# Second attention: the residual add of the output projection moves behind the parts of minus the maximum

## What was changed

VectorE's add of the previous batch's projection goes from behind the maximum of step position 5 (ahead of the parts of minus the maximum) to behind the maximum of position 6 (H - AHEAD = 6), so behind the parts. TensorE's turn of the parts of batch b waits in addition until the add of batch b - 2 has been made, since the turned parts lie in the bank of the projection.

```diff
@@ step3 of VectorE
                     if later and k == 1:
                         norm_o(b - 1)
-                    if later and k == 5:
-                        x4(b - 1)
                     if later and k == 10:
                         stats4(b - 1)
                     if later and k == 11:
@@
                     if k == H - AHEAD - 1 and (not isinstance(b, int) or b < B - 1):
                         parts_m(b + 1)
+                    if later and k == H - AHEAD:
+                        x4(b - 1)
@@ TensorE
             def turn_m(b):
                 pe.wait_ge(minus_max_parts_made, b + 1)
+                if not isinstance(b, int) or b >= 2:
+                    pe.wait_ge(x_after_attn2, b - 1)
                 pe.transpose(M3, npart[:, :], identb[0:L, 0:L]).then_inc(minus_max_turned, 1)
```

## What the kernel has to compute

```python
def _L1_xattn_ref(x, latents, w_q, w_kv, w_out, b_out):   # x: the context, latents: normed rows
    q = latents @ w_q.T
    k, v = jnp.split(x @ w_kv.T, 2, axis=-1)               # 16 heads of 16
    attn = jax.nn.softmax(jnp.einsum('blhd,bshd->bhls', q, k) * SCALE, axis=-1)
    out = jnp.einsum('bhls,bshd->blhd', attn, v).reshape(B, L, DIM)
    return out @ w_out.T + b_out
...
x = x + _L0_xattn_ref(_layernorm(x), ctx_1024, ...)
x = x + _L0_ffn_ref(_layernorm(x), ...)
x = x + _L1_xattn_ref(ctx_1024, _layernorm(x), ...)        # the change acts here
x = x + _L1_ffn_ref(_layernorm(x), ...)
```

## Baseline

| | before |
|---|---|
| median of 3 runs | 1241.8 us |
| profiled execution | 1241.97 us |
| its span | 1240.2 us |
| TensorE matmuls busy | 1072.6 us (86%) |
| VectorE busy | 874.3 us (70%) |
| ScalarE busy | 530.4 us (43%) |
| GpSimd busy | 514.5 us (41%) |
| granted TensorE clock, mean | 0.957 |
| maxima, L1326 | 512 times, 247.2 us busy |
| score products for the maxima, L1802 | 512 times, 164.0 us busy, 15.7 us idle before them |

### Its profile

How to read it: one execution, slowest core, us unless ns; L and a number is a source line. 1 busy time by engine, 2 the same in 40 slices (tenths; PEclk the granted TensorE clock), 3 DMA queues, 4 the chain that set the end, 5 groups by cost and what they waited for, 6 DMA issues and landing times.

```text
span 1240.2 us, 30762 instructions
## 1 busy us (share of the span) xinstructions
PE 1072.6 (86%) x9231; PEld 774.4 (62%) x9234; DVE 874.3 (70%) x2318; ACT 530.4 (43%) x953; POOL 514.5 (41%) x879
## 2 busy tenths in 40 slices
PE   7689999999999698989896589999999999766665
PEld 6567777777777466665553256666666666544444
DVE  4655666656655467676757678889888888578886
ACT  3312232233322111111114355666666665668885
POOL 1235444444443212222212134455544555566664
PEclk8879999999999799999999789999999999969998
DMA  9613333222332000000005687767767675630000
GB/s 227 167 49 94 93 92 87 85 84 86 92 93 81 19 1 0 0 0 0 1 1 115 136 175 155 156 153 160 154 150 160 152 160 126 205 128 25 25 25 30
DMA packets 121106, 116.08 MB, mean 94 GB/s; under 512 B 44867, under 2 KB 114022, under 8 KB 121062
## 3 DMA queue, kind: packets, MB, share of 16 engines
q1 hardware_dynamic: 119430, 115.20, 37.5%
q10 hardware_dynamic: 1632, 0.34, 0.1%
HBM read 79.15 MB, written 36.00 MB: 93 GB/s over the span
## 4 chain that ended last, share of the span: by engine, by line
PE 50%; DVE 25%; issue 11%; ACT 5%; SPq 3%; POOL 3%; DMA 2%; DVEq 1%; POOLq 0%; ACTq 0%
PE bank L1561 26%; DVE nm L1326 8%; PE bank L1719 6%; PE bank L1655 3%; PE bank L1845 2%; DVE hT L1258 2%; PE bank L1923 2%; PE bank L1644 2%; DVE yn L1247 2%; PE bank L1831 1%; ACT v_all L1054 1%; PE bank L1802 1%; POOL rs L731 1%; ACT v_all L1049 1%; DVE v_all L1446 1%
## 5 line engine op out<-in xcount | busy, mean ns | idle before, releaser
L1326 DVE TENSOR_REDUCE nm<-bank 112x1 f32<-112x375 f32 x512 | 247.2, 536 | 9.7 <-PE bank L1802 9.0
L985 ACT ACTIVATE pT<-bank 125x448 f32<-125x448 f32 x384 | 186.9, 543 | 90.8 <-PE bank L1831 88.5
L1802 PE MATMUL bank<-ks,qs 96*128 96x375 bf16 x512 | 164.0, 333 | 15.7 <-DVE nm L1326 13.4
L1831 PE MATMUL bank<-qs,ks 128*128 128x112 bf16 x1536 | 137.8, 214 | 5.3 <-DMA qs<-mrow 5.3
L1831 PEld LDWEIGHTS bank<-qs,ks 128*128 128x128 bf16 x1536 | 111.9, 99 | 26.7 <-DMA qs<-mrow 4.2
L1845 PE MATMUL bank<-pT,vaug 125*32 125x112 f32 x3072 | 101.1, 264 | 0.6 <-ACT pT L985 0.5
L936 ACT ACTIVATE yT<-bank,bcol,gcol 128x448 f32<-128x448 f32 x48 | 32.2, 721 | 160.4 <-PE bank L1701 160.4
L1719 PE MATMUL bank<-wffT,hT 128*112 128x256 f32 x384 | 99.2, 392 | 0.0
L1561 PE MATMUL bank<-wv1T,ctxT 128*125 128x256 f32 x384 | 88.0, 379 | 0.0
L1561 PE MATMUL bank<-ctxT,wk1T 128*128 128x375 f32 x256 | 86.6, 480 | 0.0
L1845 PEld LDWEIGHTS bank<-pT,vaug 125*32 125x32 f32 x3072 | 69.6, 110 | 25.0 <-issue 16.5
(11 more groups left out here) (206 smaller groups left out, 2314.6 us busy)
## 6 DMA issues: line engine op xcount, KB each, us to landing
k_parts_dram<-kp SPq DMA_DIRECT2D x192, 93.8 KB, 3.5
ks<-k_parts_dram SPq DMA_DIRECT2D x64, 281.2 KB, 4.2
cnat<-in_ctx_dram SPq DMA_DIRECT2D x32, 375.0 KB
ks<-k_parts_dram SPq DMA_DIRECT2D x64, 187.5 KB, 4.2
ks<-k_parts_dram SPq DMA_DIRECT2D x64, 93.8 KB, 3.9
q_parts_dram<-qp SPq DMA_DIRECT2D x48, 112.0 KB, 2.2
qs<-q_parts_dram SPq DMA_DIRECT2D x64, 84.0 KB, 3.4
x_stream<-in_x_dram SPq DMA_DIRECT2D x4, 896.0 KB, 13.1
```

Source lines behind the costliest of these rows:

```text
L985: act.activation(pT[:, u % 6, :], B3[u % 3][0:TP], ACT.Exp).then_inc(probs_made, 1)
L1326: dve.tensor_reduce(nm[:, h:h + 1], scores[0:L], AX_X, ALU.max, negate=True).then_inc(head_max_taken, 1)
L1802: mm(A3[h % 2 if first else h % 3], qs[par][0:KS, h * L:h * L + P], ks[par][0:KS, h * T:(h + 1) * T], start=True, stop=True).then_inc(max_ ...
L1831: last = mm(B3[c][:, j * L:(j + 1) * L], ks[par][:, h * T + c * TP:h * T + c * TP + P], qs[par][:, h * L:(h + 1) * L], start=True, stop=True)
```

## Measured

The edit saved 1.4% of the run time.

| | before | after |
|---|---|---|
| median | 1241.93 us (4 runs, 1239.08 to 1243.16; one more than above) | 1224.53 us (4 runs, 1222.68 to 1225.0) |
| ratio | | 0.9861, 95% interval 0.9842 to 0.988 |
| profiled execution / its span | 1241.97 / 1240.2 us | 1225.0 / 1223.2 us |
| VectorE idle before the add, whole run | 41.9 us, 32 times | 5.4 us, 2 times |
| mean step of the second attention | 11.19 us | 10.62 us |

The change takes away 17.4 us; 8.9 us were forecast. The mean step is taken from the start of `fin_turn`'s transpose to the next one, over the same stretch in both (755.06 to 1045.91 us, 26 steps; 755.72 to 1042.42 us, 27 steps). From the first of these 32 transposes to the last, 342.5 us (733.06 to 1075.53) became 326.4 us (734.54 to 1060.98), so 16.0 us of the change lie within the steps.

What follows compares the result with a forecast made beforehand. TensorE and VectorE were taken to bound the second attention in turn. Of 0.45 us gained at head 7's maximum, about 0.27 us a batch would last, 8 us over some 30 batches: 1233 us, range 1226 to 1241.

Steps and rivals of the forecast that it cites:

- the lead: VectorE's gain in the second attention: head 7's maximum starting near 748.0 instead of 748.44, 0.45 us earlier, not all lasting.
- The path: Second attention, from the filled wait before the add to the reciprocal: about 0.27 us a batch left, 8 us over some 30.
- The larger gain that was named: Second attention: if TensorE's place moves up too, by up to 0.45 us, the gain is 13 us.
- The sum: Head 6's score product, behind the projection on TensorE, was reckoned to end near 746.79 + 0.33 = 747.12.
- The slower outcome that was named: Add slips past the parts' transpose, delaying ScalarE's copy and the row's transfer: 0.3 us over 30 batches, 1251 us; slower 0.08.
- TensorE's wait of 0.49 us: TensorE stands still behind VectorE before the next transpose of heads; this 0.49 us can absorb the reciprocal's 0.27 us.

## Looking back

### Why the prediction was wrong

**The main cause.** The kernel became 17.4 us faster (1241.93 to 1224.53 us, ratio 0.9861), twice the forecast, because a second gain came on top of the one that was reckoned. The reckoned one was the wait of 1.31 us a step in which VectorE stood ahead of the add until TensorE's projection ended; the change fills it with the parts of minus the maximum. The second one is this. In the old order VectorE's small copy of mean and variance (112x2, L1382) came in most steps while GpSimd added the bias to the stream (0.73 us), and ended only with it: median 0.655 us instead of 0.16. 28 of the 32 copies started beside that addition or beside GpSimd's copy ahead of it, and all 28 ended 0.02 to 0.03 us behind the operation beside which they had started. The change makes the parts of minus the maximum earlier; GpSimd waits for them, so its sequence ends 1.5 us earlier against the others and is through before the copy. Four kernels give the two effects, as mean steps of the second attention:

| | copy held by GpSimd (mean 0.55 and 0.56 us) | copy not held (0.15 and 0.16 us) |
|---|---|---|
| add ahead of the parts (old order) | 11.19 us (before) | 10.82 us (one-input reduction in place of the copy) |
| add behind the parts (new order) | 10.98 us (GpSimd started behind head 6's maximum) | 10.62 us (after) |

The copy is worth 0.37 us a step in the upper row and 0.36 us in the lower, nearly all of its own shortening of 0.40 us; the removed wait is worth 0.20 to 0.21 us in either column. Over all the steps (from the first transpose of the normed heads to the last: 342.5 us before, 332.3 us with the reduction alone, 336.4 us with the new order and the copy held, 326.4 us after) that is 10.0 to 10.2 us for the copy and 5.9 to 6.1 us for the wait. In whole times: with the old order and only the copy turned into a reduction the kernel took 1229.72 us, ratio 0.9893 (0.987 to 0.9915); with the new order and the copy made to collide again 1234.57 us, ratio 0.9947 (0.9932 to 0.9963). By these ratios the copy is worth 13.3 us in the old order and 10.7 us in the new, and the removed wait 6.6 us with the copy held and 4.0 us without; each of the four is uncertain by 2 to 4 us. The larger part of the gain is the copy's in either reckoning.

The Trainium skill, "SBUF — State Buffer", section "Who interferes with whom", says that copies on VectorE in a two-port mode and GpSimd's instructions lock one pair of ports against each other for a whole instruction, and that a tensor_reduce on trn2 never contends. The traces agree: 0.71 us for the copy beside the bias addition, 0.15 us for the reduction beside the same operation. That the copy runs in such a mode, and which port it waits for, no trace here shows.

**What held.** VectorE takes the maxima of the 16 heads' scores one after another as TensorE makes the scores; the parts stand behind head 5's maximum. That VectorE's wait of 1.31 us a step ahead of the add goes, and a shorter one for the score product of the next head in turn (head 6) takes its place: yes, 0.64 us. That the add then starts at 747.6 and head 7's maximum at 748.0: measured 747.61 and 747.94, once the 1.27 us are taken off by which the projection ends later in the trace of after. That part of the lead is lost to head 9's score, which lies in TensorE's stream behind the transpose of the parts: yes, 0.18 us idle. The run that put the parts first and left the add ahead of head 6's maximum shows it as well: VectorE's wait for head 9's score grew to 0.44 us and the step stayed at 10.62 us. The path was forecast at 0.27 us a step and 8 us in all; by itself it gave 0.20 to 0.21 us a step, and 6.6 us (4.6 to 8.4) of the kernel's time, with the copy held as before. The larger gain that was named, 13 us if TensorE's place moved up too, did not come that way: the transpose of the parts starts at 748.47, with the 1.27 us taken off, where it started at 748.48. (The sum took 0.33 us for head 6's score product where the row has 0.32, which changes nothing.)

**What held of the new wait.** The transpose of the parts on TensorE now waits for the add, and this was forecast as free. In the trace of after the add ends at 749.30 and the transpose starts at 749.74, in the place behind the weighing that it had before. The slower outcome that was named, at 1251 us, needed the add to slip past that place.

**The step that failed** is the one that carried VectorE's lead unchanged from head 9's score to the reciprocal that opens the division by the sums: 0.27 us a step, and 8 us in all. It kept the old durations, with the copy at its old length, so what the copy would gain stood in the sum at nothing, without a reason. It did not ask who else is released by the parts. GpSimd is (in the trace of before its first operation in the step waited 89.6 us for them, 26 times), and with it moved what overlaps VectorE's copy. In the step that was read the reciprocal came 0.62 us earlier, not 0.27: the difference of 0.35 is the copy's 0.55 less 0.16 us, within 0.04. Over all steps the copy's share is the 0.36 to 0.37 us of the table. TensorE's wait of 0.49 us behind it did not bound the gain either: it only fell to 0.29 us in this step while the transpose of the heads came 0.61 us earlier, since TensorE's work ahead of that wait ended 0.41 us earlier too.

**It could have been read before.** The copy of 112x2 took from 0.16 to 0.71 us in one trace, for the same work, and the steps went 11.35, 11.35, 10.83 us with it. A duration that varies fourfold for one form of one instruction asks what else ends it.

**Left open.** The mean steps come from the profile of one execution of each kernel. In whole times the two gains, each measured against the old kernel, add up to 13.3 + 6.6 = 19.9 us where the ratio of both together makes 17.3 us; the intervals of the parts (2.8 us and 1.9 us to either side) cover the difference. Why the old order falls into a pattern of two held copies and one short one was not tried. Every third step differs in the other kernels too (10.59, 10.59 and 10.67 to 10.72 us in after), and the loop is unrolled by three, but that the one comes of the other is not shown.

### What to carry to other kernels

When an operation is moved, list every engine that waits for what it makes or for what now comes earlier, and look at what those engines will then run beside. Look for short operations whose duration varies within a trace, and match their ends with the ends of GpSimd's instructions; where they agree, changing the form (a reduction over an axis of length 1 in place of a copy) or the time of either can be worth nearly the whole difference if that engine sets the step, as here 0.36 to 0.37 of 0.40 us. A new wait costs nothing as long as it is over before the instruction's turn comes in its own stream, as here by 0.44 us.

### What the runs showed of the hardware

- A copy of 112x2 f32 within SBUF on VectorE, 0.16 us by itself, took up to 0.71 us beside an addition of 112x256 f32 on GpSimd and ended 0.02 to 0.03 us behind it. A reduction with one input moved the same 112x2 elements in 0.15 us beside that addition.
- Other small VectorE operations met it where they happened to lie beside GpSimd: in after one cast of 112x16 (f32 to bf16, 0.17 us elsewhere) took 0.60 us beside a GpSimd subtraction of 112x256 and another 0.66 us beside a multiplication, and both ended 0.03 us behind them.
- When the copy came while one GpSimd instruction ran and the next was ready behind it, it did not wait for the next: it ran from 772.50 to 772.86, where GpSimd's first ended at 772.84 and its second, recorded from 772.79, ran on to 773.52.
- The held operation need not be large to cost time: 0.37 us in a step of 11 us came to 10 us over the steps of the stage.
